# Weight loads issued inside the normalisations, tables made by GpSimd there, and separate load and set-up blocks dropped

## What was changed

The four load blocks and set-up blocks around the normalisations are dropped. `normalize` gets two optional arguments. With `loads`, SyncE issues the loads of the stage ahead in the normalisation's block. With `early`, GpSimd calls a function after each group's offset; for stage 1 it waits for all eight loads at group 0 and makes the mask and the identity, and makes one rotation table at each of the groups 1 and 2. The call stands inside both loops, that over the two parts (`y`, then `x`) and that over the four groups. The weights of stage 2 get tiles of their own that are loaded ahead of those of stage 3, in the same block. The memsets of stage 1 and the preparation of stage 2 move to the head of VectorE's (and ScalarE's) program in the stage's own block, with waits on TensorE, ScalarE, GpSimd and SyncE where these need them. VectorE's copy of the token numbers for stage 3 moves into the dispatch.

The diff, with context lines mostly left out:

```diff
--- before.py
+++ after.py
@@ -116,7 +116,7 @@
         own(moment_step(dve, i, stats, mean[:, :], diff[:, :], var[:, :]))
-def normalize(nc, tag, con, y, x, xn):
+def normalize(nc, tag, con, y, x, xn, loads=None, early=None):
@@ -133,6 +133,11 @@
         group = lambda g: slice(g * G, (g + 1) * G)
+
+        @block.sync
+        def _(sp):
+            if loads is not None:
+                loads(sp)
         @block.vector
@@ -184,6 +189,8 @@
                                        ALU.mult).then_inc((S.offset_y, S.offset)[i], 1)
+                    if early is not None:
+                        early(pool, g)
         @block.scalar
@@ -647,13 +654,20 @@
     loads = ((base, "rot_base"), (gain, "qk_gain"), (mask_f, "mask"), (wqkv, "wqkv"), (wo, "wo"), (w2, "w2"), (b2, "b2"), (up, "up"))
-    with nc.Block() as block:
-        @block.sync
-        def _(sp):
-            for dst, name in loads:
-                sp.dma_start(dst[tuple([slice(None)] * len(dst.shape))], dram[name]).then_inc(S.load, 16)
-    return dict(S=S, wqkv=wqkv, wo=wo, w2=w2, b2=b2, up=up, base=base, gain=gain, tab=tab, mask_f=mask_f, mask=mask,
-                ident16=ident16, loads=len(loads))
+    def issue(sp):
+        for dst, name in loads:
+            sp.dma_start(dst[tuple([slice(None)] * len(dst.shape))], dram[name]).then_inc(S.load, 16)
+
+    def prepare(pool, con, g):
+        if g == 0:
+            pool.wait_ge(S.load, len(loads) * 16)
+            pool.tensor_copy(mask[:, :, :, :], spread(mask_f[:, :, :], 2, PAIRS)).then_inc(S.prep, 1)
+            pool.tensor_copy(ident16[:, :], con["ident"]).then_inc(S.prep, 1)
+        if 0 < g <= LAYERS:
+            pool.tensor_tensor(tab[:, g - 1, :, :, :].rearrange("p j c d -> p j (c d)"), base[:, :, :, :].rearrange("p j c d -> p j (c d)"),
+                               spread(gain[:, g - 1, :, :].rearrange("p c d -> p (c d)"), 1, TILES), ALU.mult).then_inc(S.tab, 1)
+
+    return dict(S=S, wqkv=wqkv, wo=wo, w2=w2, b2=b2, up=up, tab=tab, mask=mask, ident16=ident16, issue=issue, prepare=prepare)
 def at_least(eng, sem, count):
@@ -676,7 +690,7 @@
                        "qt kt qT kT v sim0 sim1 mraw max0 max1 exp0 exp1 pt0 pt1 PT0 PT1 av0 av1 rinv o ot oT wo z_att shift fst fvar "
-                       "frs fn fnt fnT up gate value gelu hid down z_ffn b2 skew0 skew1 skew2 skew3")
+                       "frs fn fnt fnT up gate value gelu hid down z_ffn b2 edges skew0 skew1 skew2 skew3")
         hT = sb("hT", [P, SEQ + 1])
@@ -695,23 +709,6 @@
         psA, psS, psT, psF = pb("psA", 3), pb("psS", 2), pb("psT", 2), pb("psF", 1)
-        with nc.Block() as block:
-            @block.vector
-            def _(dve):
-                P_ = w["S"].prep
-                dve.memset(hT[:, 0:1], 0.0).then_inc(P_, 1)
-                dve.memset(ft[0:1, 0, D // 2:D], 0.0).then_inc(P_, 1)
-                dve.memset(kT[:, :, 0:WINDOW], 0.0).then_inc(P_, 1)
-                dve.memset(v[:, :, :, DH:DV], 1.0).then_inc(P_, 1)
-                dve.memset(v_skew[0:WINDOW, 0, :, :], 0.0).then_inc(P_, 1)
-                dve.wait_ge(w["S"].load, w["loads"] * 16)
-                dve.tensor_copy(w["mask"][:, :, :, :], spread(w["mask_f"][:, :, :], 2, PAIRS)).then_inc(P_, 1)
-                dve.tensor_copy(w["ident16"][:, :], con["ident"]).then_inc(P_, 1)
-                for l in range(LAYERS):
-                    dve.tensor_tensor(w["tab"][:, l, :, :, :].rearrange("p j c d -> p j (c d)"),
-                                      w["base"][:, :, :, :].rearrange("p j c d -> p j (c d)"),
-                                      spread(w["gain"][:, l, :, :].rearrange("p c d -> p (c d)"), 1, TILES), ALU.mult).then_inc(w["S"].tab, 1)
-
         block = ctx.enter_context(nc.Block())
@@ -742,6 +739,7 @@
                 sp.dma_start(ft[0:1, 1:TILES, h:D], z[P - 1:P, t:t + TILES - 1, h:D]).then_inc(S.shift, 16)
+            sp.wait_ge(S.edges, 5)
             for k in range(-AHEAD, UNITS + TILES):
@@ -881,6 +879,8 @@
                 last.then_inc(S.down, 1)
+            pe.wait_ge(w["S"].prep, 2)
+            pe.wait_ge(S.edges, 5)
             for k in range(-AHEAD, UNITS + 2 * TILES):
@@ -1137,6 +1137,12 @@
                 dve.tensor_tensor(hid[:, :, :], hid[:, :, :], gl[:, :, :], ALU.mult).then_inc(S.hid, 1)
+            dve.memset(hT[:, 0:1], 0.0).then_inc(S.edges, 1)
+            dve.memset(ft[0:1, 0, D // 2:D], 0.0).then_inc(S.edges, 1)
+            dve.memset(kT[:, :, 0:WINDOW], 0.0).then_inc(S.edges, 1)
+            dve.memset(v[:, :, :, DH:DV], 1.0).then_inc(S.edges, 1)
+            dve.memset(v_skew[0:WINDOW, 0, :, :], 0.0).then_inc(S.edges, 1)
+            dve.wait_ge(S.edges, 5)
             dve.wait_ge(w["S"].tab, LAYERS)
@@ -1213,7 +1219,22 @@
 GROUPS2 = 3
-def stage2(nc, xn_tok, y_tok, con, dram):
+def stage2_load(nc, ctx, dram):
+
+    sb = lambda n, s: ctx.enter_context(nc.sbuf_tensor(f"s2_{n}", s, F32))
+    S = semaphores(nc, ctx, "w2", "load")
+    tiles = dict(m_in=sb("win", [P, 2 * INNER + 2 * SSTATE + SHEADS]),
+                 m_small=sb("small", [P, GROUPS2 * (TAPS + 1) + 2 * SHEADS + 2 + 2]), m_out=sb("wout", [P, 2, D]),
+                 m_tri=sb("tri", [P, P]), m_strict=sb("strict", [P, P]))
+
+    def issue(sp):
+        for name, dst in tiles.items():
+            sp.dma_start(dst[tuple([slice(None)] * len(dst.shape))], dram[name]).then_inc(S.load, 16)
+
+    return dict(S=S, loads=len(tiles), issue=issue, **tiles)
+
+
+def stage2(nc, xn_tok, y_tok, con, w):
@@ -1223,16 +1244,13 @@
     with ExitStack() as ctx:
         sb = lambda n, s: ctx.enter_context(nc.sbuf_tensor(f"s2_{n}", s, F32))
-        S = semaphores(nc, ctx, "s2", "load prep own xt xT dtp u absu ex ln dt a cum dec pBC px1 px0 pz23 pz01 taps conv silu C "
+        S = semaphores(nc, ctx, "s2", "prep own xt xT dtp u absu ex ln dt a cum dec pBC px1 px0 pz23 pz01 taps conv silu C "
                   "xtok G seg Xdt Btok Xs Gm E R M St smul state Y off y yg yt yT sq rl rs out ytok")
         WC = 2 * INNER + 2 * SSTATE + SHEADS
-        win = sb("win", [P, WC])
-        small = sb("small", [P, GROUPS2 * (TAPS + 1) + 2 * SHEADS + 2 + 2])
+        win, small, wout, tri, strict = (w[n] for n in ("m_in", "m_small", "m_out", "m_tri", "m_strict"))
         cw = small[:, 0:GROUPS2 * (TAPS + 1)].rearrange("p (g t) -> p g t", g=GROUPS2)
         dt_bias, Alog, Dcol, norm_w = (small[:, o:o + 4], small[:, o + 4:o + 8], small[:, o + 8:o + 10], small[:, o + 10:o + 12])
-        wout = sb("wout", [P, 2, D])
-        tri, strict = sb("tri", [P, P]), sb("strict", [P, P])
         diagD = sb("diagD", [P, 2, P])
@@ -1250,28 +1268,6 @@
         junk, ssq, lrs, rs = sb("junk", [P, INNER]), sb("ssq", [P, NT]), sb("lrs", [P, NT]), sb("rs", [P, NT])
-
-        with nc.Block() as block:
-            @block.sync
-            def _(sp):
-                for dst, name in ((win[:, :], "m_in"), (small[:, :], "m_small"), (wout[:, :, :], "m_out"),
-                                  (tri[:, :], "m_tri"), (strict[:, :], "m_strict")):
-                    sp.dma_start(dst, dram[name]).then_inc(S.load, 16)
-
-            @block.scalar
-            def _(act):
-                act.wait_ge(S.load, 5 * 16)
-                act.activation(A[:, :], Alog, ACT.Exp).then_inc(S.prep, 1)
-
-            @block.vector
-            def _(dve):
-                dve.memset(eps[:, :], EPS).then_inc(S.own, 1)
-                dve.wait_ge(S.load, 5 * 16)
-                for h in range(2):
-                    dve.tensor_scalar(wout[:, h, :], wout[:, h, :], norm_w[:, h:h + 1], None, ALU.mult).then_inc(S.own, 1)
-                    dve.tensor_scalar(diagD[:, h, :], con["ident"], Dcol[:, h:h + 1], None, ALU.mult).then_inc(S.own, 1)
-                dve.wait_ge(S.prep, 1)
-                dve.tensor_scalar(A[:, :], A[:, :], -1.0, None, ALU.mult).then_inc(S.own, 1)
         pb = lambda n, s: ctx.enter_context(nc.psum_tensor(f"s2_{n}", s, F32))
@@ -1389,6 +1385,8 @@
                 last.then_inc(S.out, 1)
+            pe.wait_ge(w["S"].load, w["loads"] * 16)
+            pe.wait_ge(S.own, 5)
             for k in steps:
@@ -1463,6 +1461,9 @@
                 load_functions()
             load_functions()
+            act.wait_ge(w["S"].load, w["loads"] * 16)
+            act.activation(A[:, :], Alog, ACT.Exp).then_inc(S.prep, 1)
+            act.wait_ge(S.own, 5)
             for k in steps:
@@ -1503,6 +1504,7 @@
                 pool.tensor_tensor(yg[:, k % 2, :], y[:, :], zs[:, b % 2, c, :], ALU.mult).then_inc(S.yg, 1)
+            pool.wait_ge(w["S"].load, w["loads"] * 16)
             for k in steps:
@@ -1589,6 +1591,13 @@
                                          op0=ALU.mult, op1=ALU.add).then_inc(S.ytok, 1)
+            dve.memset(eps[:, :], EPS).then_inc(S.own, 1)
+            dve.wait_ge(w["S"].load, w["loads"] * 16)
+            for h in range(2):
+                dve.tensor_scalar(wout[:, h, :], wout[:, h, :], norm_w[:, h:h + 1], None, ALU.mult).then_inc(S.own, 1)
```

(39 more changed lines are left out.)

## The program it belongs to

```python
x = L0_attn_x
x = x + _layernorm(_L0_attn_ref(_layernorm(x), W_dt, b_dt, W_B, W_C, A_log, D_param))        # stage 0
x = x + _layernorm(_L0_ffn_ref(_layernorm(x), wqkv, q_scale, k_scale, wo, ln_g, ln_b, w1, b1, w2, b2))  # stage 1
x = x + _layernorm(_L1_attn_ref(_layernorm(x), W_in, conv_w, conv_b, dt_bias, A_log, D, norm_w, W_out)) # stage 2
x = x + _layernorm(_L1_ffn_ref(_layernorm(x), centroids, ln_g, ln_b, w1, b1, w2, b2))        # stage 3
```

## The kernel as it stood

| what | before |
|---|---|
| median of three runs | 1779.52 us |
| profiled execution | 1783.38 us |
| its span | 1781.6 us |
| PE busy | 1324.0 us (74%) |
| VectorE (DVE) busy | 1202.8 us (68%) |
| ScalarE (ACT) busy | 981.8 us (55%) |
| GpSimd (POOL) busy | 701.7 us (39%) |
| last ACT copy of stage 0 begins | 333.12 us, and takes 1.07 us |
| first VectorE work of the normalisation before stage 1, last ACT group of it | 339.62 us, 365.62 to 367.27 us |
| VectorE set-up of stage 1 (five memsets, mask, identity, two tables) | 368.07 to 372.02 us |
| last GpSimd operation of stage 1 | 1235.00 us, and takes 1.26 us |
| last ACT group of the normalisation before stage 2 | 1269.96 to 1271.61 us |
| load and set-up block of stage 2 | 1272.33 to 1277.42 us |

### Its profile

How to read it: one execution, slowest core, us unless ns; L and a number is a source line. 1 busy time by engine, 2 the same in 40 slices (tenths; PEclk the granted TensorE clock), 3 DMA queues, 4 the chain that set the end, 5 groups by cost and what they waited for, 6 DMA issues and landing times. The chain is left out here.

```text
span 1781.6 us, 30974 instructions
## 1 busy us (share of the span) xinstructions
PE 1324.0 (74%) x9787; PEld 892.5 (50%) x9851; DVE 1202.8 (68%) x3117; ACT 981.8 (55%) x2226; POOL 701.7 (39%) x746
## 2 busy tenths in 40 slices
PE   2377877348889988998898998863289888650984
PEld 1144444125566665665666665652156556440874
DVE  5788887567677777687777776732667878540674
ACT  4745554447676767666767677631543443450552
POOL 1367777433333332333333323300422222346465
PEclk9667777769999999999999999986578999755997
DMA  2000000201111111011111110101600000002320
GB/s 55 0 0 1 1 1 1 98 9 29 28 25 26 24 27 25 21 24 29 28 23 28 22 29 19 26 15 62 173 7 4 4 7 4 4 7 96 88 60 15
DMA packets 44496, 50.81 MB, mean 29 GB/s; under 512 B 21025, under 2 KB 32163, under 8 KB 44210
## 3 DMA queue, kind: packets, MB, share of 16 engines
q1 hardware_dynamic: 41554, 42.48, 9.4%
q0 software_dynamic: 2784, 6.35, 1.1%
HBM read 17.15 MB, written 11.97 MB: 16 GB/s over the span
## 5 line engine op out<-in xcount | busy, mean ns | idle before, releaser
L938 ACT ACTIVATE a_prob<-a_psS,a_nmax,a_rc 128x128 f32<-128x128 f32 x512 | 192.2, 456 | 123.5 <-DVE a_nmax L1095 121.2
L1023 POOL TENSOR_TENSOR a_qr<-a_cq,a_sq_rot 128x512 f32<-128x512 f32 x64 | 81.5, 1273 | 336.8 <-DVE a_sq_rot L1070 336.8
L773 PE MATMUL a_psA<-s_wqkv,a_hT 128*128 128x512 f32 x384 | 186.3, 622 | 18.1 <-issue 16.7
L1093 DVE TENSOR_REDUCE a_mraw<-a_psS 128x4 f32<-128x512 f32 x128 | 87.8, 686 | 101.1 <-PE a_psS L791 99.4
L773 PEld LDWEIGHTS a_psA<-s_wqkv,a_hT 128*128 128x128 f32 x384 | 70.1, 196 | 96.2 <-issue 94.4
L427 POOL TENSOR_TENSOR s_root<-s_ss,con_sb 128x4 f32<-128x4 f32 x104 | 104.7, 1007 | 31.6 <-DVE s_ss L384 28.5
L1026 POOL TENSOR_TENSOR a_ck<-a_ck,a_sk_rot 128x512 f32<-128x512 f32 x64 | 81.7, 1277 | 73.0 <-DVE a_sk_rot L1070 73.0
L520 PE MATMUL s_psY<-s_hC,con_sb 128*128 128x320 f32 x208 | 108.4, 624 | 1.2 <-POOL s_hC L434 1.2
L836 PE MATMUL a_psA<-a_v_skew,a_probT 128*64 128x65 f32 x1024 | 85.2, 226 | 30.6 <-issue 25.5
L867 PE MATMUL a_psT<-a_fnT,s_up 128*128 128x512 f32 x192 | 97.9, 634 | 12.3 <-issue 8.3
L474 ACT COPY s_Cs<-s_psC 128x320 f32<-128x320 f32 x104 | 44.2, 425 | 107.7 <-POOL s_hC L434 93.0
(11 more groups left out here) (295 smaller groups left out, 3840.6 us busy)
## 6 DMA issues: line engine op xcount, KB each, us to landing
a_v_skew<-a_v SPq DMA_DIRECT2D x112, 130.0 KB, 2.4
by_expert<-s_pad SPq DMA_DIRECT2D x1, 5050.5 KB, 29.0
e_blk<-by_expert SPq DMA_DIRECT2D x39, 129.5 KB, 2.2
s_wts<-ew SPq DMA_DIRECT2D x8, 515.0 KB, 7.9
a_ft<-y_tok SPq DMA_DIRECT2D x16, 128.0 KB
a_ft<-y_tok SPq DMA_DIRECT2D x16, 127.0 KB
s_wqkv<-wqkv SPq DMA_DIRECT2D x1, 1536.0 KB, 8.4
s_Cs<-s_xc SPq DMA_DIRECT2D x8, 128.0 KB, 2.2
```

The source lines that it names most:

```text
L773: pe.matmul(psA[:, i, :], h, w["wqkv"][:, layer(n), i, :], start=True, stop=True).then_inc(sem, 1)
L938: last = act.activation(prob[:, r, p, :], psS[:, r, p * P:(p + 1) * P], ACT.Exp, bias=nmax[:, r, p:p + 1], scale=rc[:, k % 4, h:h + 1])
L1023: pool.tensor_tensor(qr[:, :], cq[:, :], sq_rot[:, :], ALU.add).then_inc(S.qr, 1)
L1093: step(dve, dve.tensor_reduce(mraw[:, r, :], psS[:, r, :].rearrange("p (h c) -> p h c", h=PAIRS), AX.X, ALU.max, negate=True), S.mraw, 2 * ...
```

## Timing with the edit

Run time stayed within half a per cent, down by 0.26%.

| | before | after |
|---|---|---|
| median, 20 runs each | 1777.50 us (1775.05 to 1787.10) | 1774.01 us (1771.19 to 1784.34) |
| mean, 20 runs each | 1779.48 us | 1774.57 us |
| ratio | | 0.9974, 95% interval 0.9963 to 0.9985 |
| profiled execution, its span | 1783.38 us, 1781.6 us | 1775.66 us, 1773.9 us |

The account below looks back on a forecast made before the run. TensorE's idle time around the normalisations before stages 1 and 2 was taken to move the kernel's end one for one: -10.4 + 6.5, about -4 us, plus 0.1 to 0.2 for the copy, giving 1776 us, range 1769 to 1785 us.

Parts of the forecast that it names:

- the change within 0.5%: Whole kernel: time neither faster nor slower than before by over 0.5%, chance 0.76.
- forecast -10.4 us: Before stage 2: VectorE begins 6.2 us sooner and the load block behind the normalisation goes, another 4.2 us.
- forecast +6.5 us: Before stage 1: GpSimd waits for eight loads until 349.5 us; TensorE starts near 378 to 379.5 instead of 372.34.
- GpSimd's chain behind the wait: Before stage 1: six groups, four tables, mask and identity twice; 11.5 + 10 + 3.4 = 25 us, ending near 374.5.
- six pairs of power and offset: GpSimd's groups left after the wait before stage 1: about 2.1 us each, nearer 1.85 undisturbed, 11.5 us in all.
- Mask, identity and tables: GpSimd before stage 1: four tables at 2.5 us each, and mask and identity twice at 1.7 us.
- From GpSimd's end to TensorE: Before stage 1: ScalarE's last group 1.65 us, the block's end 0.8 us and the memsets 0.7 us.
- forecast about -4 us: Whole kernel: -10.4 us before stage 2 plus +6.5 us before stage 1, or -0.2%.
- 0.1 to 0.2 us forecast for the copy of the token numbers: In the dispatch: the copy moved there adds 0.1 to 0.2 us.
- The rival: GpSimd before stage 1: six operations at 5 us each lose some 22 us, near 1791 us; slower by over 0.5%: 0.10.

Follow-up runs that it names:

- state-space half: Kernel before with only the stage 2 and 3 loads moved inside the normalisation before stage 2, set-up at the head of the stage's block: 1767.51 us, ratio 0.9913.
- attention half: Kernel before with only the stage 1 loads inside the normalisation, GpSimd making mask, identity and tables there in both parts, two blocks dropped: 1784.48 us, ratio 1.0021.

## Afterwards

### Why the prediction was right, and where it was off

The kernel was forecast at 1776 us, 0.2% faster, in a range of 1769 to 1785 us, with the change within 0.5% as the likeliest case. It took 1774.01 us, 0.26% faster by the ratio. The forecast added its sum to 1779.52 us, the median of three runs of before; 20 runs have 1777.50 us. The 2.0 us by which 1776 us was too high lie in that starting value.

**The main cause.** Two moves of opposite sign nearly cancel. Before stage 2, TensorE's idle time fell by 10.4 us (43.55 to 33.14), because two stretches went in which all engines waited for loads to be issued or to land. Before stage 1, it rose by 8.6 us (38.86 to 47.50). There GpSimd stops for 9.05 us in the middle of the normalisation until eight loads have landed, and then makes the mask and the tables twice; nothing behind the wait in its program ran during it, and ScalarE, VectorE and TensorE wait for that. Each half alone showed its sign: with only the state-space half changed the kernel took 1767.5 us, with only the attention half changed 1784.5 us, beside 1779.4 us of before.

**Before stage 2: forecast -10.4 us, measured -10.4 us.** The forecast took 6.2 us for the load block ahead of the normalisation and 4.2 us for the one behind it. The trace has VectorE 0.05 us behind SyncE's first load, and 1.8 us from the last ScalarE group to TensorE instead of 6.1 us. Against a second profile of before, which was idle 43.97 us there, it is -10.8 us.

**Before stage 1: forecast +6.5 us, measured +8.6 us.** The mechanism was the one named: the wait for all loads, everything of both parts behind it, and the double work. Sizes were off. The largest is GpSimd's chain behind the wait, put at 25 us; it took 27.4 us (350.84 to 378.28). The forecast had six pairs of power and offset for 11.5 us; they are seven (three of `y`, four of `x`), at 2.2 us each 15.5 us. Mask, identity and tables gave 1.5 us of that back: a table took 2.34 us for an estimated 2.5, mask and identity together 1.2 us for 1.7. From GpSimd's end to TensorE passed 3.6 us for 3.15, and the wait ended at 350.84 us for a forecast 349.5, in an execution in which stage 0 ended 0.9 us later. The terms of the forecast add up to a start of TensorE at 349.5 + 25 + 3.15 = 377.65 us, which is +5.3 us; it set down 378 to 379.5 us, and took +6.5, without a term for the difference. So the terms were 3.3 us too small, and that margin hid 1.2 us of it.

**What the wait and the double work cost.** With the early work in the second part alone, where the loads have landed, TensorE waited 35.7 us from the end of stage 0; with it in the first part alone, 42.0 us; in both, 46.8 us; before the change, 38.2 and 38.7 us in two profiles. So the wait costs 6.3 us and the second copy 4.8 us. What the dropped blocks gave there, 2.5 to 3.1 us net of GpSimd's slower tables, was more than used up. With the early work in the second part alone the kernel took 1765.2 us, 8.8 us less than the changed one. The forecast took the wait for all eight loads as given. The early work reads three of them, and these had landed by 340.7 us, before GpSimd came to its wait at 341.8; a kernel that waits for the three alone was not run.

**The sum: forecast about -4 us, -1.8 us by the two waits, -3.5 us by the medians, -4.6 us by the ratio.** Against the second profile of before, the two waits give -2.8 us (46.8 for 38.7 and 31.1 for 41.9). That the forecast sum agrees with the timings is in part luck, since the loss before stage 1 was set 2.1 us too small. What lies between the waits and the timings is not shown to come from the change: the kernel before, timed against itself, gave a ratio of 1.0022 (1.0002 to 1.0042), nearly as far from 1 as the change's 0.9974. For the same reason the gain of a quarter of a per cent is less certain than its interval says; that the sum is a small gain rests on the two waits. The profiled spans, 7.7 us apart, mislead: 6 us of that are a stage 2 of 268.8 us in the first profile of before, in which TensorE's clock rose again some 10 us later; it took 260.2 us in the second profile of the same kernel. A pause of 12.5 us put before stage 2 raised the median by 16.3 us and the profiled execution by 10.4 us, so a small further gain from the shorter idle time, by way of the clock, is neither shown nor excluded. The 0.1 to 0.2 us forecast for the copy of the token numbers was not measured.

**The rival.** A kernel at 1791 us was set out for the case that GpSimd's four tables and two mask casts take 5 us each. They took 1.04 to 2.38 us, so this path was not taken.

### What to carry to other kernels

A wait in an engine's program holds all that follows it there, also work that has no need of what is waited for. Put it as late as the work that others need allows: moving it from the first to the second pass took 6.3 us off TensorE's wait with the same work. And wait for no more than is read: here one semaphore count stood for eight loads where three were needed, and these three had landed before the wait began. A hook inside nested loops runs once for each pass of the outer one; count its executions in the trace (four tables where two were needed), and count the groups behind a wait in the same way. Where a change moves less than half a per cent, read it from the idle stretch that it touches, and profile the kernel before a second time before a difference elsewhere is given a cause.

### What the runs showed of the hardware

- VectorE and GpSimd held each other up. A VectorE `tensor_scalar` on 128x8, which takes 0.15 us, took 2.18 us when it began 0.19 us after GpSimd's table multiply of 2.34 us (357.02 to 359.36), and ended at 359.39, 0.03 us behind it; the 16 scalings of the last stretch took 6.21 us beside a table and 4.18 us without. In turn GpSimd's power on 128x8, 1.64 us without such a neighbour, took 2.64 us when it began 0.05 us after a VectorE addition of 1.20 us. The Trainium skill, page "SBUF — State Buffer", section "Who interferes with whom", says that a `tensor_scalar` can enter a mode of VectorE that also takes the port pair shared with GpSimd, and that whoever issues first then has the pair for its whole instruction while the other blocks. The trace agrees with this for the `tensor_scalar` of 2.18 us, which ended with GpSimd's instruction.
- The same table multiply (128x1024, f32) took 2.34 us on GpSimd and, two of them in 2.34 us, 1.17 us each on VectorE in the kernel before: GpSimd took 2.0 times as long. The Trainium skill, page "GPSIMD Engine Reference", section "Performance versus the Vector engine", has a two-input addition take 1.96 times as long on GpSimd. The trace agrees.
- In two profiles of the same program TensorE's clock was at full for some 3.5 us, beginning about 15 us after stage 2's first matmul, fell back to half, and rose again, to stay up for over 16 us, in the window from 24 to 26 us in one and from 34 to 36 us in the other, although the engine had done the same for 24 us; stage 2 took 260.2 and 268.8 us. The Trainium skill, page "TensorE: Matmul & The Clock Gate", part 1, calls the point of the rise run-variable; these two profiles agree.
